# Reordered loads and engine streams in a four-layer graph network kernel; one scalar add moved from GpSimd to VectorE

### Which function is being tuned?

```python
def reference(x, adj, ...):                      # x (32, 256, 128), adj (32, 256, 256)
    x = _layernorm(x + _L0_gnn_ref(x, adj, ...))        # gated GNN
    x = _layernorm(x + _L1_gnn_ref(x, adj, ...))        # GIN
    x = _layernorm(x + _L2_gnn_ref(x, adj, ...))        # conv + distances + GRU
    x = _layernorm(x + _L3_gnn_ref(x, adj, adj, ...))   # attention, 8 heads
    return x
# L0: norm = (adj.sum(-1) + 1e-6) ** -0.5
#     f_hom = adj @ ((x @ theta) * norm) * norm ; f_het = x @ W_h
#     gate = sigmoid(x @ W_t + b_t)
#     elu(gate * f_hom + (1 - gate) * f_het)
# L1: relu(((1 + eps) * x + adj @ x) @ W1 + b1) @ W2 + b2
# L2: h = relu(bn1(conv1d_1(x))); x_conv = relu(bn2(conv1d_17(h)) + x)
#     s = x @ w_se.T + b_se ; A = exp(-|s_i - s_j|^2) ; mask is adj
#     x_nmp = (A * adj) @ relu(x @ w_msg.T + b_msg) ; GRU([x_conv, x_nmp], x)
# L3: scores = q k^T / 4 + adj * W_e[h], -inf where adj == 0 ; softmax ; @ v ; @ W_o.T
# layernorm: (x - mean) / sqrt(var + 1e-5)
```

### What was edited?

The order of nearly all lists is altered. Among the loads, the first graph's adjacency moves behind its xT and the row constants, the first transposed adjacency ahead of the remaining front constants, and the second transposed adjacency ahead of the third graph's adjacency and the fourth's xT. The batch-norm folding on VectorE (`fold_norms`) moves behind the second graph's mix, and the addition that makes 1 + eps of the GIN layer becomes a function of its own, `shift_eps`, with its own semaphore. The last graph's `var + epsilon` is computed by VectorE in place of GpSimd. On TensorE, 12 fillers in place of 15 stand ahead of the first projection, none in place of 2 behind it, 5 in place of 4 ahead of the second graph's projections, and 4 in place of 2 ahead of `gin_out(0)`. The hunks that only swap neighbours in the middle of the lists are left out.

```diff
@@ -275,31 +275,31 @@
             def load_conv2():
                 sp.dma_start(conv2_w, conv2).then_inc(ready["conv2_loaded"], 16)
 
-            load_adj(0)
             load_xT(0)
             load_rows()
+            load_adj(0)
             load_consts(0, D, "w0_hom")
             load_consts(D, START["ident"], "w0_het")
+            load_adjT(0)
             load_consts(START["ident"], LAYER_START, "front_const")
-            load_adjT(0)
+            load_adj(1)
             load_xT(1)
-            load_adj(1)
+            load_x(0)
+            load_x(1)
             load_xT(2)
+            load_adjT(1)
+            load_adj(2)
+            load_consts(LAYER_START, SPLIT_START, "layer_const")
             load_xT(3)
-            load_x(0)
-            load_adj(2)
-            load_x(1)
-            load_adjT(1)
             load_adj(3)
-            load_consts(LAYER_START, SPLIT_START, "layer_const")
             load_adjT(2)
             load_split(0)
             load_split(1)
             load_conv2()
+            load_adjT(3)
             load_split(2)
             load_x(2)
             load_x(3)
-            load_adjT(3)
             for g in range(LAST):
 
                 sp.wait_ge(ready["result"], T * (g + 1))
@@ -327,7 +327,7 @@
             def scaled_ident():
 
                 pool.wait_ge(ready["front_const"], 16)
-                pool.wait_ge(ready["setup_dve"], 1)
+                pool.wait_ge(ready["one_eps"], 1)
                 pool.tensor_scalar(eps_ident[:], const("ident"), one_eps[:], 1.0, ALU.mult, ALU.mult).then_inc(ready["eps_ident"], 1)
 
             def self_loops(g):
@@ -400,8 +400,6 @@
 
             def last_layer_norm(t):
 
-                pool.wait_ge(moments_ready[3], T * LAST + t + 1)
-                pool.tensor_scalar(var_eps[3][:, t:t + 1], moments[3][:, t, 1:2], EPS, None, ALU.add).then_inc(var_eps_ready[3], 1)
                 pool.wait_ge(var_eps_ready[3], BATCH + t)
                 pool.tensor_tensor(rstd[3][:, t:t + 1], var_eps[3][:, t:t + 1], minus_half[:, 0:1], ALU.pow).then_inc(rstd_ready[3], 1)
 
...
@@ -416,52 +414,52 @@
 
             setup()
             degree_norm(0)
+            scaled_ident()
+            self_loops(0)
             batch_norm_roots()
-            scaled_ident()
             degree_norm(1)
-            self_loops(0)
             layer_norm(0, 0)
+            residual_bias(0)
+            self_loops(1)
             degree_norm(2)
-            self_loops(1)
             self_loops(2)
-            residual_bias(0)
-            layer_norm(0, 1)
             degree_norm(3)
             layer_norm(1, 0)
+            layer_norm(0, 1)
             residual_bias(1)
             split_conv2(0)
             split_conv2(1)
             split_conv2(2)
+            residual_conv(0)
+            masks(0)
             split_conv2(3)
-            masks(0)
-            residual_conv(0)
+            near_edges(0)
             layer_norm(1, 1)
-            near_edges(0)
             layer_norm(2, 0)
+            near_edges(1)
...
@@ -659,32 +657,31 @@
                 act.wait_ge(ready["o_pT"], e + 1)
                 act.activation(oT_all[:], att[:, 0:N], ACT.Copy).then_inc(ready["oT_all"], 1)
 
+            round_rows()
             degree(0)
-            round_rows()
             front_hom(0)
+            front_gate(0)
             front_het(0)
-            front_gate(0)
             degree(1)
-            front_het(1)
             front_exp(0)
             front_hom(1)
+            front_gate(1)
+            front_het(1)
+            keep_hT(0)
             degree(2)
-            front_gate(1)
+            front_het(2)
+            hidden(0)
+            degree(3)
+            front_exp(1)
+            split_weights(0)
+            front_hom(2)
+            split_weights(1)
             front_gate(2)
-            keep_hT(0)
-            front_exp(1)
-            hidden(0)
-            front_hom(2)
-            degree(3)
...
@@ -863,9 +861,12 @@
                 free(dve.memset(factor_l[64:96], -0.5))
                 free(dve.memset(factor_r[96:128], -0.5))
 
+            def shift_eps():
+                dve.wait_ge(ready["front_const"], 16)
+                dve.tensor_scalar(one_eps[:], const("eps"), 1.0, None, ALU.add).then_inc(ready["one_eps"], 1)
+
             def fold_norms():
                 dve.wait_ge(ready["front_const"], 16)
-                free(dve.tensor_scalar(one_eps[:], const("eps"), 1.0, None, ALU.add))
                 dve.wait_ge(ready["bn_rstd"], 1)
                 for k, bn in enumerate(("bn1", "bn2")):
                     free(dve.tensor_tensor(bn_scale[:, k:k + 1], bn_rstd[:, k:k + 1], const(bn, 0, 1), ALU.mult))
@@ -1102,6 +1103,8 @@
                 dve.bn_stats(stats[3][:, t], last_out[t][:, N:N + D]).then_inc(stats_ready[3], 1)
                 dve.wait_ge(stats_ready[3], T * LAST + t + 1)
                 dve.bn_aggr(moments[3][:, t], stats[3][:, t]).then_inc(moments_ready[3], 1)
+                dve.wait_ge(moments_ready[3], T * LAST + t + 1)
+                dve.tensor_scalar(var_eps[3][:, t:t + 1], moments[3][:, t, 1:2], EPS, None, ALU.add).then_inc(var_eps_ready[3], 1)
 
             def finish_last_norm(t):
                 dve.wait_ge(rstd_ready[3], BATCH + t)
@@ -1110,23 +1113,24 @@
 
             clear()
             split_rows()
-            fold_norms()
+            shift_eps()
             front_mix(0)
             front_relu(0)
             front_elu(0)
             front_norm(0)
             front_mix(1)
+            fold_norms()
             front_relu(1)
+            gin_out(0)
             front_elu(1)
-            gin_out(0)
-            split_weights(0)
             gin_norm(0)
             setup_edges()
+            split_weights(0)
             front_norm(1)
+            split_x2T(0)
             split_weights(1)
-            split_x2T(0)
+            split_c1(0)
             embeddings(0)
...
@@ -1247,9 +1251,9 @@
             shift(3, 7)
             finish_norm(1)
             finish_sum(2)
+            finish_norm(2)
             divide_last(0)
             divide_last(1)
-            finish_norm(2)
             finish_last_moments(0)
             finish_last_moments(1)
             finish_last_norm(0)
@@ -1591,34 +1595,34 @@
                 pe.matmul(last_out[t][:, N:N + D], oT_all[:, t * P:(t + 1) * P], const("wo"), start=False, stop=True, skip_group_check=True
                           ).then_inc(ready["wo_p"], 1)
 
-            warm(13)
-            warm(1)
+            warm(11)
             warm(1)
             project_hom(0)
-            warm(1)
-            warm(1)
             project_het(0)
             front_aggregate(0)
-            project_het(1)
-            project_hom(1)
             warm(1)
             warm(1)
             warm(1)
             warm(1)
+            warm(1)
+            project_het(1)
+            project_hom(1)
             project_het(2)
+            front_aggregate(1)
             warm(1)
-            front_aggregate(1)
             gin_aggregate(0)
             project_hom(2)
             gin_hidden(0)
             warm(1)
             warm(1)
+            warm(1)
+            warm(1)
             gin_out(0)
+            project_het(3)
+            front_aggregate(2)
             project_hom(3)
             warm(1)
             warm(1)
-            project_het(3)
-            front_aggregate(2)
             turn_x2(0)
             prime_score()
             warm(1)
...
@@ -1628,14 +1632,14 @@
             gin_hidden(1)
             conv2_hi_hi(0, 0)
             conv2_hi_hi(0, 1)
+            conv2_hi_lo(0, 0)
             gin_out(1)
-            conv2_hi_lo(0, 0)
+            distances(0)
             conv2_hi_lo(0, 1)
-            distances(0)
             conv2_lo_hi(0, 0)
             conv2_lo_hi(0, 1)
```

More of the change, by code:

```diff
@@ L222, in gnn_stack_kernel @@
         products = """
-            w0_hom w0_het front_const layer_const conv2_loaded w_hi w_lo conv2_hi conv2_lo setup_dve setup_chain minus_half minus_we minus_ident bn_var bn_rstd stored
+            w0_hom w0_het front_const layer_const conv2_loaded w_hi w_lo conv2_hi conv2_lo setup_dve one_eps setup_chain minus_half minus_we minus_ident bn_var bn_rstd stored
             rows row_hi row_pair idle eps_ident adj_diag deg deg_eps norm hom_p het_p hom_in het gate_tanh agg0 hom_het gated mixed mixed_exp relu_part
@@ L434, in _ @@
             split_conv2(2)
+            residual_conv(0)
+            masks(0)
             split_conv2(3)
-            masks(0)
-            residual_conv(0)
+            near_edges(0)
             layer_norm(1, 1)
-            near_edges(0)
             layer_norm(2, 0)
+            near_edges(1)
             residual_conv(1)
             layer_norm(0, 2)
-            masks(1)
-            near_edges(1)
             residual_bias(2)
             layer_norm(1, 2)
+            residual_conv(2)
+            masks(1)
+            layer_norm(2, 1)
+            layer_norm(0, 3)
             self_loops(3)
```

(158 more changed lines are left out.)

7 lines of the change are left out of this document (1 added, 6 removed).

### What did one profiled run look like?

How to read it: one execution, slowest core, us unless ns; L and a number is a source line. 1 busy time by engine, 2 the same in 40 slices (tenths; PEclk the granted TensorE clock), 3 DMA queues, 4 the chain that set the end, 5 groups by cost and what they waited for, 6 DMA issues and landing times.

```text
span 144.9 us, 3281 instructions; the slowest of 8 cores (143.9 to 144.9 us)
## 1 busy us (share of the span) xinstructions
PE 133.8 (92%) x1102; PEld 112.9 (78%) x1102; DVE 100.3 (69%) x365; ACT 98.2 (68%) x229; POOL 69.2 (48%) x100
## 2 busy tenths in 40 slices
PE   6999788999899999999999999999999999899960
PEld 2475666899899987998997789999959987689530
DVE  6147567429579878989869188797785886397462
ACT  3448286992456668999996999997938755636520
POOL 2346785999304092130385902015760039998213
PEclk9999999999999999999999999999999999999998
DMA  4889997000000000000000000000010000000111
GB/s 109 160 232 274 328 297 264 14 0 0 7 0 0 0 0 5 0 0 2 5 0 0 7 0 0 0 5 2 0 36 5 0 0 0 0 5 2 41 36 36
DMA packets 4196, 6.78 MB, mean 47 GB/s; under 512 B 466, under 2 KB 2516, under 8 KB 4052
## 3 DMA queue, kind: packets, MB, share of 16 engines
q1 hardware_dynamic: 4180, 6.57, 15.5%
HBM read 6.05 MB, written 0.52 MB: 45 GB/s over the span
## 4 chain that ended last, share of the span: by engine, by line
PE 60%; POOL 11%; ACT 6%; DVE 6%; DMA 6%; issue 5%; SPq 4%; POOLq 0%; DVEq 0%; ACTq 0%
PE layer_bank_b L1382 11%; PE turn_bank L1522 8%; DMA adjT_in<-in_adjT 6%; PE att_bank L1549 5%; PE score_bank L1498 5%; POOL conv_lo L354 3%; SPq L251 3%; PE layer_bank_a L1413 3%; POOL mask L374 3%; PE node_bank L1337 2%; PE turn_bank L1528 2%; POOL nearT L391 2%; PE node_bank L1270 2%; PE node_bank L1344 1%; PE turn_bank L1312 1%
## 5 line engine op out<-in xcount | busy, mean ns | idle before, releaser
L319 POOL TENSOR_SCALAR var_eps<-moments 128x2 f32<-128x2 f32 x15 | 4.0, 270 | 51.3 <-DVE moments L897 51.0
L1058 DVE CUSTOM_DVE_ANT_0 weights<-score_bank,mask 128x256 f32<-128x256 f32 x44 | 16.2, 420 | 5.8 <-issue 4.1
L622 ACT ACTIVATE score_bank<-adj_in,minus_we 128x512 f32<-128x512 f32 x22 | 14.9, 692 | 4.3 <-DVE lowest L1058 4.3
L1522 PE MATMUL turn_bank<-consts,weights 128*128 128x128 f32 x112 | 17.1, 275 | 0.6 <-DVE lowest L1058 0.4
L630 ACT ACTIVATE weights<-weights,lowest 128x256 f32<-128x256 f32 x32 | 14.0, 508 | 0.9 <-DVE lowest L1058 0.9
L1522 PEld LDWEIGHTS turn_bank<-consts,weights 128*128 128x128 f32 x112 | 12.5, 140 | 2.1 <-issue 1.5
L366 POOL TENSOR_TENSOR edge<-edge,mask 128x512 f32<-128x512 f32 x10 | 11.7, 1168 | 0.8
L321 POOL TENSOR_TENSOR rstd<-var_eps,minus_half 128x2 f32<-128x2 f32 x15 | 11.0, 736 | 1.3
L639 ACT ACTIVATE weightsT<-turn_bank 128x512 f32<-128x512 f32 x12 | 7.2, 598 | 6.4 <-PE turn_bank L1528 6.2
L1382 PE MATMUL layer_bank_b<-c_lo,conv_hi 128*128 128x256 f32 x68 | 9.6, 288 | 0.0
L1277 PE MATMUL layer_bank_c<-idle 128*128 128x512 bf16 x27 | 8.3, 438 | 1.3 <-POOL idle L324 1.3
(11 more groups left out here) (266 smaller groups left out, 411.2 us busy)
## 6 DMA issues: line engine op xcount, KB each, us to landing
weightsT<-in_conv SPq DMA_DIRECT2D x1, 1088.0 KB, 12.7
adj_in<-in_adj SPq DMA_DIRECT2D x4, 256.0 KB, 6.6
adjT_in<-in_adjT SPq DMA_DIRECT2D x4, 256.0 KB, 8.5
xT_in<-in_xT SPq DMA_DIRECT2D x4, 128.0 KB, 5.7
x_in<-in_x SPq DMA_DIRECT2D x4, 128.0 KB, 9.7
consts<-in_packed SPq DMA_DIRECT2D x1, 512.0 KB, 8.7
consts<-in_packed SPq DMA_DIRECT2D x1, 384.0 KB, 10.1
out<-result SPq DMA_DIRECT2D x3, 128.0 KB, 1.7
```

What stands on the lines that cost most here:

```text
L622: act.activation(score_bank(a, h)[:], adj_in[:, a].rearrange("p t m -> p (t m)"), ACT.Copy, scale=minus_we[:, h:h + 1]).then_inc(ready["se ...
L1058: dve.tensor_tensor_reduce(out=weights[:, h % GH, cols], in0=score_bank(a, h)[:, cols], in1=bias[:, cols], scale=1.0, scalar=HUGE, op0=ALU ...
L1522: last = pe.matmul(turn_bank(a, h)[:, k * N + t * P:k * N + (t + 1) * P], weights[:, h % GH, t * N + k * P:t * N + (k + 1) * P], const("id ...
```

### What were the times without the change?

| | before |
|---|---|
| time, median of 3 runs | 146.62 us (146.48 to 146.64) |
| profiled execution, its time | 146.82 us |
| its span, first to last instruction, slowest core (core 6) | 144.9 us |
| spans of the 8 cores | 143.9 to 144.9 us |
| mean granted TensorE clock of the 8 cores | 0.988 to 0.999 |
| TensorE matmul busy | 133.8 us (92%), 1102 instructions |
| VectorE busy | 100.3 us (69%) |
| ScalarE busy | 98.2 us (68%) |
| GpSimd busy | 69.2 us (48%) |
| read from HBM, written | 6.05 MB, 0.52 MB |

### Did it help?

Run time went down by 0.51%.

| | before | after |
|---|---|---|
| time, median | 146.62 us (6 runs beside those of after) | 145.87 us (6 runs, 145.58 to 146.12) |
| ratio after to before | | 0.9949, 95% interval 0.9933 to 0.9965 |
| time of the profiled execution | 146.82 us | 145.59 us |
| span of its slowest core | 144.9 us | 143.8 us |
| start of the last normalisation, mean of the 8 cores | 142.11 us | 141.13 us |

The kernel is faster by 0.75 us (146.62 - 145.87), or 0.5%.

A forecast was written before the change was run, and what follows sets the result against it. The prediction took loads to bound the start, a full TensorE the stretch between, and one GpSimd chain the end: 146.6 - 0.8 (front) - 0.3 (end) = 145.5 us, with 144.6 to 146.7 in 8 of 10 cases.

The forecast's parts named there:

- the front: Start of the kernel: new load order and earlier normalised x of graph 0 let TensorE start 0.8 us earlier.
- the tail: End of the kernel: with the last epsilon on VectorE, GpSimd's second power follows the first at about 141.7, 0.3 us less.
- the wait of 1.04 us: Front, TensorE idle ahead of 15.32 us for the second graph's transposed adjacency; new loads can give back no more than this.
- the fold on VectorE: Front: batch norms no longer folded ahead of graph 0's mix, helping its normalised x come about 0.5 us earlier.
- An earlier start passes through, the swaps in the middle count as nothing: After the front: TensorE busy 19.95 of 20 us, so the 0.8 us passes through; middle order swaps count as nothing.
- The way to slower: First projection: fewer fillers, TensorE idles, clock at half level; front loses 1 to 2 us, about 147.3 us; slower 0.13.

### Why was the prediction right in its time and wrong about the front?

The kernel went from 146.62 to 145.87 us. Two changes of the lists make the gain. The first is at the end: with the last graph's epsilon added by VectorE, the last normalisation stands 4.72 us behind the copy of the last attention product in place of 5.11 us, and with this edit alone the kernel took 146.31 us beside 146.70 us before. The second is in the middle: GpSimd now multiplies the first graph's nearness with its adjacency ahead of the second graph's GIN layer norm. TensorE waited 0.41 us for this product before and does not wait in the new kernel; with this pair alone put back it waited 1.25 us and the kernel took 146.70 us, and with all the other swaps of the middle put back and this pair kept it took 145.91 us.

The engines' new orders also bring the end of the front forward by about 1.1 us, but this is worth nothing without the new middle: with the new front, the new tail and the old middle the kernel took 146.60 us. What it adds to the new middle is open. The new middle in the old front took 146.41 us beside 146.78 us, and these 0.37 us with the 0.39 us of the tail are already the whole 0.75 us. By the traces something is left for the front: the last normalisation is 0.98 us earlier in the mean of the cores (142.11 to 141.13), of which the tail is 0.39 and the new middle alone 0.26 us, so 0.33 us.

The forecast of 145.5 us was near in time because its term for the tail was right; that the other 0.36 us (0.75 - 0.39) came at all was luck, since they did not come from what it had counted.

- **The tail, counted at 0.3 us: right.** The prediction said that the second power need no longer wait for GpSimd's second epsilon. It gained 0.39 us; the small rest is the first half's chain, which became shorter as well (on core 6 the first power starts 0.78 us after the start of the first half's statistics in place of 0.91 us).
- **The step that failed: the front, counted at 0.8 us, for the new order of the loads.** The prediction took the wait of 1.04 us for the second transposed adjacency as what the loads would give back. With the new loads alone the kernel was slower, 147.22 us beside 146.70 us, because VectorE has the front constants 1.1 us later and its old order needs them before the first graph's mix, which started 0.98 us later. With the old loads put back into the kernel after it took 145.92 us, the same as with the new. What brings the first graph forward is the new order of the engine lists; the trace shows VectorE taking up the first graph's mix as soon as TensorE has it, where before it folded the batch norms first. The end of the front is 0.85 us earlier with the old loads and 1.14 us with the new. Which engine's order brings how much was not taken apart. The prediction did name the fold on VectorE, but only as a part of the 0.8 us, and gave the first place to the transfer.
- **Its evidence was one core.** The 1.04 us were those of the slowest core, and the longest of the eight: three cores showed no such wait, the other four 0.17 to 0.78 us. In the mean of the cores the fourth graph's aggregation is 0.65 us earlier, which is near the 0.8 us by its size only, and not for the reason given.
- **"An earlier start passes through, the swaps in the middle count as nothing": wrong.** A TensorE that is busy 19.95 of 20 us from 60 us on says nothing about 25 to 41 us. There the chain is GpSimd's. With the new front and the old middle the 1.08 us lead was gone at 41 us (0.10 us behind the kernel before), TensorE idled 1.57 of 9 us, and the kernel took 146.60 us with the gain of the tail included. The swaps that the forecast counted as nothing are worth 0.37 us in the old front, and one pair of them 0.69 to 0.83 us in the new one.
- **The way to slower, a clock at the half level through fewer fillers: did not happen.** The granted clock is 1.00, the full level, in the window from 6 to 15 us in the kernel after, and the first graph's aggregation takes 1.05 us on core 6, where it took 1.16 us before.
- **The size.** The sum gave 1.1 us, the median moved 0.75 us. In the kernel after, the front's lead is 1.14 us where the first graph's transposed x is copied (24 us), but only 0.40 us where GpSimd's chain starts, in part because VectorE's new order puts a split of weights ahead of the normalisation that this chain needs (it starts at 24.10 us on core 6, though GpSimd's part of it is done at 23.64 us); the chain itself is then 0.97 us shorter (9.64 in place of 10.61 us) for the new middle. Why TensorE, with no wait for GpSimd left, is no more than 0.65 us ahead at 41 us is open.

The middle and the front are not additive in the traces. At the fourth graph's aggregation the new front with the old middle is 0.10 us late, the new middle alone 0.18 us early, and both together 0.65 us early.

### What carries over to other kernels?

Before counting an earlier start as a gain, follow the chain of waits from there to the next place where the engines meet, in the stretch itself: a share of busy time taken elsewhere hides the one engine that will hold the lead back, and the wait then appears at an instruction that nobody touched. When many lists are reordered at once, put single parts back and also in alone; here one part alone was slower, one gained nothing without another, and one pair of calls decided more than all other swaps of the middle together. Then add up the parts that gained alone and compare them with the whole: what is over is all that the remaining parts can claim. Size a wait for a transfer from all cores, since the slowest core is the one where it was longest.

### What did the runs show of the hardware?

In the kernel before, an elementwise instruction on GpSimd took 2.6 times as long beside VectorE as elsewhere (1622 against 632 ns). The four additions `x_b<-x,consts` in its trace, core 6 (duration min, median, max):

```profile
L415 POOL TENSOR_TENSOR x_b<-x,consts x4: 632/642/1622, 19.5 to 76.4; 128x256 f32<-128x256 f32 x4
```

The one of 1622 ns is the second graph's, at the head of GpSimd's chain to nearT, and it stands beside two VectorE subtractions with both inputs in SBUF (timeline before):

```profile
25.25 0.95 DVE L889 TENSOR_TENSOR w_lo<-consts,w_hi 128x768 fp32r<-128x768 f32 x1
25.41 1.62 POOL L415 TENSOR_TENSOR x_b<-x,consts 128x256 f32<-128x256 f32 x1 [1.44 <-DVE x L902]
26.11 0.42 DVE L954 TENSOR_TENSOR x2T_lo<-x2T,x2T_hi 128x256 fp32r<-128x256 f32 x1
```

It goes the other way too. With the new front and the old middle, VectorE's normalisation of the second graph began beside the nearness product (36.26 to 37.52) and took 1.53 us (core 1):

```profile
36.32 1.53 DVE L903 TENSOR_SCALAR x<-y,moments,rstd 128x128 f32<-128x128 f32 x2
```

With GpSimd's pair swapped, the product starts at 35.02 (core 7) and lies beside another VectorE instruction, which takes 1.50 us in place of 0.43, while the normalisation, now behind the product, takes 0.60 us:

```profile
35.09 1.50 DVE L916 SCALAR_TENSOR_TENSOR gated<-gate_tanh,hom_het 128x256 f32<-128x256 f32 x1
...
37.67 0.60 DVE L903 TENSOR_SCALAR x<-y,moments,rstd 128x128 f32<-128x128 f32 x2 [0.22 <-POOL rstd L321]
```

The Trainium skill, page "SBUF — State Buffer", section "Who interferes with whom", says that a VectorE instruction with two SBUF inputs contends with a GpSimd instruction that reads SBUF. The addition beside the subtractions above agrees with that: 1.62 us against 0.63 us. No run here moved the subtractions away, so that they lengthen GpSimd's chain by 1 us in the kernels before and after alike is read from the trace and not shown by an experiment.
